# Linear attention of layer 1 moved from the pair sums to the batch norm stage, with 56 scatters there and three strip buffers

**Profiler page.** The page is one execution under the profiler, slowest core; times in us unless marked ns, Lnnn a source line. Parts: engine busy times, 40 slices in busy tenths (PEclk is TensorE's granted clock), DMA queues, the critical chain, the costliest instruction groups (busy, mean ns, idle before and its releaser), DMA issues. The chain is left out here.

```text
span 5149.1 us, 67814 instructions
## 1 busy us (share of the span) xinstructions
PE 4222.7 (82%) x19765; PEld 3145.5 (61%) x19765; DVE 3224.6 (63%) x6298; ACT 2149.5 (42%) x7759; POOL 3126.8 (61%) x2075
## 2 busy tenths in 40 slices
PE   6789689889776788888887788569965999999987
PEld 4567467667563566666666566445532888887565
DVE  7666476576376888888888687631124444444465
ACT  2742463463361566666666587312211222221121
POOL 2013388788787777777775887788864454544100
PEclk9989889999898798888888899679987999999999
DMA  9999832332333888888886445369964656563010
GB/s 310 291 342 329 246 56 38 50 56 35 44 44 65 251 262 265 262 267 265 262 266 209 78 93 108 79 166 293 296 194 138 234 216 242 217 229 111 1 31 25
DMA packets 757965, 896.57 MB, mean 174 GB/s; under 512 B 382199, under 2 KB 617240, under 8 KB 754324
## 3 DMA queue, kind: packets, MB, share of 16 engines
q1 hardware_dynamic: 326870, 611.49, 35.4%
q0 software_dynamic: 411376, 263.90, 23.6%
q10 hardware_dynamic: 19406, 17.44, 1.1%
HBM read 668.25 MB, written 222.64 MB: 173 GB/s over the span
## 5 line engine op out<-in xcount | busy, mean ns | idle before, releaser
L737 POOL DMA_INDIRECT pairs<-REC,FARC x800 | 1688.8, 2111 | 603.1 <-issue 229.3
L1102 PE MATMUL a_pa<-a_VW,identf 128*128 128x260 f32 x1760 | 553.2, 469 | 208.0 <-issue 119.2
L994 POOL DMA_INDIRECT a_KV<-kv_tab,KEYS x556 | 541.0, 973 | 173.3 <-issue 158.8
L1102 PEld LDWEIGHTS a_pa<-a_VW,identf 128*128 128x128 f32 x1760 | 391.5, 234 | 289.9 <-issue 124.9
L2663 DVE TENSOR_TENSOR AIN<-AIN,w_pin 128x512 f32<-128x512 f32 (+1 forms) x325 | 216.4, 666 | 375.4 <-PE w_pin L2700 375.2
L1065 ACT ACTIVATE a_VW<-a_KV,a_VW 128x64 f32<-128x64 f32 x1668 | 407.3, 334 | 2.7
L994 POOL DMA_INDIRECT XN<-kv_tab,KEYS x324 | 314.2, 970 | 98.7 <-issue 93.8
L2708 PE MATMUL w_pout<-XN,w_tT 128*128 128x256 f32 x1250 | 320.1, 380 | 0.0
L2677 ACT ACTIVATE w_tT<-w_pt 128x256 f32<-128x256 f32 (+1 forms) x300 | 117.5, 392 | 456.9 <-PE w_pt L2695 455.2
L2598 POOL TENSOR_TENSOR RES<-RES,REC 128x1600 f32<-128x1600 f32 x52 | 187.8, 3626 | 190.5 <-DMA REC<-pairs 190.2
L2021 PE MATMUL m_bank<-m_VX,m_QK 128*128 128x256 f32 x1200 | 282.7, 392 | 1.9 <-ACT m_QK L1923 1.9
(11 more groups left out here) (662 smaller groups left out, 10067.0 us busy)
## 6 DMA issues: line engine op xcount, KB each, us to landing
pairs<-ZERO SPq DMA_DIRECT2D x32, 5000.0 KB, 45.1
e_W<-in_L_ffn_w SPq DMA_DIRECT2D x192, 512.0 KB, 5.7
REC<-pairs SPq DMA_DIRECT2D x100, 800.0 KB, 8.0
RES<-pairs SPq DMA_DIRECT2D x13, 3200.0 KB
HB<-pairs SPq DMA_DIRECT2D x12, 3200.0 KB
m_crow<-cell_tab SPq DMA_DIRECT2D x71, 488.3 KB
row_tab<-a_arow SPq DMA_DIRECT2D x220, 130.0 KB, 4.4
a_tyb<-ty_tab SPq DMA_DIRECT2D x110, 256.0 KB
```

Source lines behind the costliest of these rows:

```text
L737: pool.indirect_dma_start(self.pairs[half], bass.IndirectOffsetOnAxis(self.FARC[:, i:i + 1].bitcast(I32), 0), self.REC[:, i, 0:4].bitcast( ...
L994: pool.indirect_dma_start(KV[t % UB][:, j, :], None, self.kv_tab, bass.IndirectOffsetOnAxis(self.SIDX[:, t * ROW + j:t * ROW + j + 1], 0)) ...
L1102: last = pe.matmul(sums[t % NA], self.identf[:, :], VW[:, t % NV, e, :, :], start=e == 0, stop=e == ROW - 1)
```

**Starting point.**

| what | us |
|---|---|
| time, median of 3 runs (5135.75 to 5141.38) | 5136.15 |
| profiled execution, its own time | 5150.87 |
| profiled execution, span of the trace | 5149.1 |
| TensorE busy (82% of the span) | 4222.7 |
| VectorE busy (63%) | 3224.6 |
| GpSimd busy (61%) | 3126.8 |
| GpSimd scatters (line 737), 800 of 2.11 us | 1688.8 |
| ScalarE busy (42%) | 2149.5 |

**Task.**

```python
# xn = layernorm(x): the input of both branches of layer 1
# graph branch
mean = jnp.mean(feat, axis=0)
var = jnp.var(feat, axis=0)
h = (feat - mean) * jax.lax.rsqrt(var + EPS) * gamma + beta
feat_in = h @ W_in + b_in
feat_out = h @ W_out + b_out
a_in = jax.ops.segment_sum(feat_in[src] * iw[:, None], dst, num_segments=N)
a_out = jax.ops.segment_sum(feat_out[dst] * ow[:, None], src, num_segments=N)
a = jnp.concatenate((a_in, a_out), axis=1)
xi = a @ W_x2i + b_x2i
hh = h @ W_h2h
...
# linear attention branch, 8 heads of 64
q, k, v = jnp.split(jnp.einsum('bnc,fc->bnf', x, Wqkv), 3, axis=-1)
k = _inst_norm_lastdim(k)
v = _inst_norm_lastdim(v)
dots = jnp.einsum('bhnd,bhne->bhde', k, v)
out = jnp.einsum('bhnd,bhde->bhne', q, dots) / n
out = jnp.einsum('bnf,cf->bnc', out, Wout) + bout
```

**Patch.**

`LinAtt` goes, and its work moves into `batch_norm`, now `prepare`, in a loop over the 25 tiles which also holds the squares for the column variance. The weights are centered per head once, in place of k and v in each tile. K and V stay in PSUM; the dots accumulate in PSUM over all tiles. `pair_sums` keeps the strips alone, written out without a loop, with a third strip buffer `TB` and a second bank for `pout`. Scatters are distributed anew: 2 and 4 fewer in two of the mixer layers, 10 fewer in route (28), 26 fewer in experts (107 where 133 were), and 56 in `prepare` where 14 were.

```diff
-BESIDE = (32, 142, 150, 70)
+BESIDE = (32, 140, 146, 70)
-LAST = 14
+LAST = 56
-class LinAtt:
 ...
-                    self.place_pairs(pool, 38)          # route
+                    self.place_pairs(pool, 28)
 ...
-    def batch_norm(self, HB):
+    def prepare(self, HB, AIN):
 ...
+                    dve.wait_ge(s_lw, 32)
+                    for ch in range(2):
+                        dve.tensor_tensor(LW[:, ch, :], LW[:, ch, :], wide_row, ALU.subtract)
 ...
                     dve.wait_ge(s_sum, 1)
                     dve.tensor_scalar(mean[:, :], psum, 1.0 / N, None, ALU.mult)
-                    for t in range(NT):
-                        dve.tensor_tensor(HB[:, t, :], XN[:, t, :], mean[:, :], ALU.subtract).then_inc(s_cen, 1)
+                    for t in range(NT + 4):
+                        if 3 <= t < NT + 3:
+                            e = t - 3
+                            both = va[:, e % 2, :]
+                            dve.wait_ge(s_ls, e + 1)
+                            dve.tensor_tensor(both[:, 0:LH], both[:, 0:LH], both[:, LH:], ALU.mult)
+                            dve.drain()
+                            dve.reciprocal(both[:, 0:LH], both[:, 0:LH])
+                            dve.drain()
 ...
+                            need(dve, s_dot, e - 1)
+                            dve.tensor_tensor(heads(KH[:, e % 2, :]), heads(pk[e % 3][:, :]), both[:, 0:LH].unsqueeze(2).to_broadcast([P, LH, LD]), ALU.mult).then_inc(s_kn, 1)
+                        if t < NT:
+                            need(dve, s_sq, t - 1)
+                            dve.tensor_tensor(cen[:, t % 2, :], XN[:, t, :], mean[:, :], ALU.subtract).then_inc(s_cen, 1)
+                        if 2 <= t < NT + 2:
+                            e = t - 2
+                            dve.wait_ge(s_sk, e + 1)
+                            dve.tensor_reduce(va[:, e % 2, :], heads(SQ[:, e % 2, :]), AX.X, ALU.add).then_inc(s_va, 1)
 ...
                 @block.scalar
-                    for t in range(NT):
-                        act.wait_ge(s_cen, t + 1)
-                        need(act, s_sq, t - 1)
-                        act.activation(sq[:, t % 2, :], HB[:, t, :], ACT.Square).then_inc(s_sqr, 1)
+                    for t in range(NT + 2):
+                        if t < NT:
+                            act.wait_ge(s_tr, t + 1)
+                            need(act, s_kv, t - 1)
+                            act.activation(rowT[:, t % 2, :, :], chunks(pt[:, 0:D], 2), ACT.Copy).then_inc(s_tt, 1)
+                            act.wait_ge(s_cen, t + 1)
+                            act.activation(cen[:, t % 2, :], cen[:, t % 2, :], ACT.Square).then_inc(s_sqr, 1)
+                        if 1 <= t <= NT:
+                            e = t - 1
+                            act.wait_ge(s_kv, e + 1)
+                            need(act, s_va, e - 1)
+                            act.activation(SQ[:, e % 2, 0:LI], pk[e % 3][:, :], ACT.Square)
+                            act.activation(SQ[:, e % 2, LI:], pv[e % 2][:, :], ACT.Square).then_inc(s_sk, 1)
+                            need(act, s_dot, e - 3)
+                            act.activation(VV[:, e % 4, :], pv[e % 2][:, :], ACT.Copy).then_inc(s_vc, 1)
+                        if 2 <= t:
+                            act.wait_ge(s_va, t - 1)
+                            act.activation(va[:, t % 2, :], va[:, t % 2, :], ACT.Sqrt, scale=1.0 / LD, bias=self.eps[:, :]).then_inc(s_ls, 1)
 ...
                 @block.tensor
+                    for t in range(NT + 4):
+                        if t < NT:
+                            need(pe, s_tt, t)
+                            for ch in range(2):
+                                last = pe.transpose(pt[:, half(ch)], XN[:, t, half(ch)], self.identf[:, :])
+                            last.then_inc(s_tr, 1)
+                        if t >= 4:
+                            e = t - 4
+                            pe.wait_ge(s_kn, e + 1)
+                            pe.wait_ge(s_vc, e + 1)
+                            for f in range(LC):
+                                last = pe.matmul(pd[:, half(f)], KH[:, e % 2, half(f)], VV[:, e % 4, half(f)], start=e == 0 and f == 0, stop=e == NT - 1 and f == LC - 1)
+                            last.then_inc(s_dot, 1)
+                        if t < NT:
+                            rows = slice(0, TAIL if t == NT - 1 else P)
+                            pe.wait_ge(s_sqr, t + 1)
+                            pe.matmul(pvar, self.ones[rows, :], cen[rows, t % 2, :], start=t == 0, stop=t == NT - 1).then_inc(s_sq, 1)
+                        if 1 <= t <= NT:
+                            e = t - 1
 ...
+                            for j, into in enumerate((pk[e % 3], pv[e % 2])):
+                                for ch in range(2):
+                                    last = pe.matmul(into[:, :], rowT[:, e % 2, ch, :], LW[:, ch, j * LI:(j + 1) * LI], start=ch == 0, stop=ch == 1)
+                            last.then_inc(s_kv, 1)
 ...
     def pair_sums(self, HB, AIN, AOUT):
+            places = (RES, HB, TB)
                 @block.sync
-                        if t > 1:
-                            sp.wait_ge(s_in, NG * (t - 1))
-                            sp.wait_ge(s_tr, NQ * (t - 1))
-                        self.load_strip(sp, t, (RES, HB)[t % 2])
+                        need(sp, s_in, NG * (t - 2))
+                        need(sp, s_tr, NQ * (t - 2))
+                        self.load_strip(sp, t, places[t % 3])
 ...
                 @block.tensor
-                            L.on_pe(pe, t, v)
-                    both(pe, strip)
-                    L.finish_pe(pe)
```

More of the change, by code:

```diff
@@ L2433, in _ @@
                     steps(dve, NT, NU, 0, step)
-    def batch_norm(self, HB):
+    def prepare(self, HB, AIN):
         nc, a, XN = self.nc, self.a, self.XN
         n = self.sem
-        s_w, s_in, s_st, s_rt, s_xn, s_sum, s_cen, s_sqr, s_sq, s_var, s_sd, s_row, s_col, s_q, s_p, s_pr, s_g, s_ge, s_bz = (n(f"b_{x}") for x in (
-            "w", "in", "st", "rt", "xn", "sum", "cen", "sqr", "sq", "var", "sd", "row", "col", "q", "p", "pr", "g", "ge", "bz"))
+        s_w, s_in, s_st, s_rt, s_xn, s_sum, s_cen, s_sqr, s_sq, s_sd, s_row, s_col, s_q, s_p, s_pr, s_g, s_ge, s_bz = (n(f"b_{x}") for x in (
+            "w", "in", "st", "rt", "xn", "sum", "cen", "sqr", "sq", "sd", "row", "col", "q", "p", "pr", "g", "ge", "bz"))
+        s_lw, s_lo, s_lc, s_bo, s_tr, s_tt, s_kv, s_vc, s_sk, s_va, s_ls, s_kn, s_dot, s_bd, s_cd, s_ct, s_ctt, s_m, s_ms, s_m2, s_wq = (n(f"l_{x}") for x in (
+            "w", "o", "c", "bo", "tr", "tt", "kv", "vc", "sk", "va", "ls", "kn", "dot", "bd", "cd", "ct", "ctt", "m", "ms", "m2", "wq"))
@@ L2442, in batch_norm @@
         s_park, s_land = n("b_park"), n("b_land")
-        self.s_whole, self.s_part, self.s_sum = self.soft_sems("w_x", 2), self.soft_sems("w_c", 2), self.soft_sems("w_sum", 1)[0]
+        self.s_whole, self.s_part, self.s_sum = self.soft_sems("w_x", 3), self.soft_sems("w_c", 2), self.soft_sems("w_sum", 1)[0]
         G, SROW, TROW, XC = self.G, self.SROW, self.TROW, self.XC
+        LH, LD = 8, 64
+        LI, LC = LH * LD, LH * LD // P
         with ExitStack() as c:
             sb = lambda name, shape, dt=F32: self.sb(c, "b_" + name, shape, dt)
-            pb = lambda name, shape, dt=F32: self.pb(c, "b_" + name, shape, dt)
-            WT, WX, WH = sb("WT", [P, 2, 2, D]), sb("WX", [P, 4, 2 * D]), sb("WH", [P, 2, 2 * D])
-            PR, Q = sb("PR", [P, 4, 2 * D]), sb("Q", [P, 2, D])
-            bcol, bz, bx, last_one = sb("bcol", [P, 2, 2]), sb("bz", [P, 2, 2, P]), sb("bx", [1, 2 * D]), sb("last_one", [1, P])
+            room, more = (x[:, :, :].rearrange("p t d -> p (t d)") for x in (AIN, HB))
+            WX, PR = (room[:, j * 2048:(j + 1) * 2048].rearrange("p (c f) -> p c f", c=4) for j in range(2))
+            WH, WT = room[:, 4096:5120].rearrange("p (c f) -> p c f", c=2), room[:, 5120:6144].rearrange("p (c j f) -> p c j f", c=2, j=2)
+            LW = more[:, 0:2048].rearrange("p (c f) -> p c f", c=2)
+            Wq, WoT, M = (more[:, 2048 + j * 1024:3072 + j * 1024].rearrange("p (c n) -> p c n", c=LC) for j in range(3))
+            CD, CDT = (more[:, 5120 + j * 512:5632 + j * 512].rearrange("p (c n) -> p c n", c=LC) for j in range(2))
+            KH, VV, SQ = sb("KH", [P, 2, LI]), sb("VV", [P, 4, LI]), sb("SQ", [P, 2, 2 * LI])
+            wide_row = SQ[:, 0, :]
+            rowT, cen = sb("rowT", [P, 2, 2, P]), sb("cen", [P, 2, D])
+            va, wm, wq, bo, bd = sb("va", [P, 2, 2 * LH]), sb("wm", [P, 2, 2 * LH]), sb("wq", [P, LC]), sb("bo", [P, D]), sb("bd", [P, P])
+            Q, bcol, bz = sb("Q", [P, 2, D]), sb("bcol", [P, 2, 2]), sb("bz", [P, 2, 2, P])
+            bx, last_one = sb("bx", [1, 2 * D]), sb("last_one", [1, P])
@@ L2451, in batch_norm @@
             vec, col, low = sb("vec", [P, 2, D]), sb("col", [P, 4]), sb("low", [P, 1])
```

(210 more changed lines are left out.)

230 lines of the change are left out of this document (18 added, 212 removed).

**Forecast.** The prediction took TensorE to bound the pair sums, a ring of waits the new stage, and GpSimd the experts: 5136 - 130 + 187 - 23 = 5170 us, range 5115 to 5215, slower with chance 0.73.

**After the run.** Slower: a run takes 0.61% more time than it did.

| what | before | after |
|---|---|---|
| time, median of 10 runs, us | 5138.76 (5122.72 to 5150.91) | 5169.78 (5162.24 to 5180.4) |
| ratio to before, 95% interval | | 1.0061 (1.0047 to 1.0076) |
| profiled execution, span of its trace, us | 5149.1 | 5165.6 |
| from the first instruction to route, us | 3299.7 | 3275.7 |
| route, us | 97.9 | 95.6 |

The stages are cut at the start of their first instruction of a kind: the load of `r_gw`, the first gather of `e_XS`, that of `c_Y`, the table load or first weight load, the first transpose of the pair sums, the first of the gates. The kernel became slower by 0.61%, 31 us. The stage with the linear attention grew by 212 us, the pair sums gave back 134, the experts 36.

A forecast was written before the change was run, and what follows sets the result against it.

The forecast's parts named there:

- this ring: Batch norm stage: TensorE, ScalarE and VectorE wait on each other in turn; 8.2 us per turn, 205 us for 25 tiles.
- the way to a faster kernel: New stage: the ring overlaps, TensorE's own 5.3 us per tile count; stage 75 us shorter, time 5095 us.
- Pair sums, 130 us gained: Pair sums without linear attention: 24.5 us per strip, 25 strips 613 us, with start and end some 625 us.
- how much the third buffer carries: Pair sums: loads every 24.5 us, 212 GB/s becoming some 256, which the third buffer should carry.
- New stage, 187 us more: Batch norm stage with the moved linear attention: about 273 us where it took 86.
- The 30 us ahead of the loop: New stage: 30 us ahead of the ring until the mean is known.
- the 35 to 40: New stage: 35 to 40 us behind the ring, for blocks and closing products.
- 25 turns of 8.2 us: New stage: 3.6 us of products, three PSUM reads of 0.6 us, an estimated 2.8 us for the rest; 205 us.
- the clock as a way to a slower kernel: New stage: TensorE's granted clock falls in the ring's gaps, as in the batch norm (0.78); time up to 5220 us.
- Experts, 20 us gained: Experts: GpSimd sets the pace over 389 us; with 26 scatters fewer TensorE and the DMA take over, 20 us gained.
- Mixer and route, 3 us gained: Mixer and route: fewer scatters there bring 3 us.
- The 56 scatters are hidden: New stage: 56 scatters, some 2.4 us each, 134 us, and strip 0 behind them fit beside the ring.

**Why the prediction was right, and where its terms were off.**

The change made the kernel 31 us slower (5138.8 to 5169.8 us, ratio 1.0061, 1.0047 to 1.0076); forecast were 5170 us and slower. The mechanism was right, but that the total came out so close is luck: by stages, the new stage cost 25 us more than forecast, and the other stages together gave back 26 us more.

The main cause of the loss is the order of TensorE's instructions in the new stage. In each turn TensorE waits for the centered square of tile t before it multiplies K and V of tile t-1; ScalarE can only then read those and take the root; VectorE waits for that root before it centers tile t+1. So the stage grew from 87.9 to 300.1 us, while the pair sums and the experts gave back 170. The forecast read this ring from the diff, and it is shown: with the products of K and V put ahead of that wait, and nothing else changed, the stage fell from 300 to 204.5 us, the turn from between 8.0 and 9.7 us to 4.98, and the kernel to a ratio of 0.990 to the kernel before, 83 us below the changed one. The forecast also named the way to a faster kernel, a ring that overlaps, so that TensorE's own work of 5.3 us per tile counts. The reordered kernel does just that, at 4.98 us per tile; the changed kernel doesn't. Of the 96 us between the two stages some 25 can be put down to the clock, by the run with products put into the gap (below); the rest, an estimate of 70 us, is the ring at full clock.

- **Pair sums, 130 us gained: 134** (754.4 to 620.2 us). The forecast took the 1.96 us per two columns that the last strip of the kernel before showed without the attention as the pace of all strips, and that held. It left open how much the third buffer carries: with two buffers the stage took 652 us, so 32 us came from the buffer and 102 from the rest of the change there, above all the products that left.
- **New stage, 187 us more: 212.** The 30 us ahead of the loop came true, and the 42 us behind its last products are slightly above the 35 to 40. Between them the forecast put 25 turns of 8.2 us, 205 us, and the trace shows 228. The mis-sized term is this turn of the ring. At the full clock it takes 8.0, but in 17 of the 25 turns the products of K and V took some 5.3 us in place of 3.6, and the granted clock over the stage was 0.85. With five unused products put into TensorE's gap in 21 of the turns the granted clock in the loop stayed at 0.98, most turns at 8.0, and the stage lost 25.5 us. The forecast named the clock as a way to a slower kernel and left it out of the sum.
- **One turn of 14.6 us** falls in the 15 us in which GpSimd adds up strip 0, the first of the 25 strips. There VectorE's centering took 3.67 us in place of 0.42 (last section). This was not in the sum. A turn of 10.1 us just ahead of it ended before GpSimd began.
- **Experts, 20 us gained: 36** (426.0 to 390.5 us). That GpSimd paces them was right: with all scatters put back the stage took 424 us, against 389 in three kernels with 26 fewer. The forecast had read the stage wrong: it took a window of 389 us for the whole of it, and from the first gather to the combine it is 426. TensorE's waits for gathered rows fell from 42 to 11 us, which is most of the gain.
- **Mixer and route, 3 us gained: about 9,** 6 ahead of route and 2.4 in it, by the run with all scatters put back. The two profiled executions, before and after, differ by 24 us ahead of route; most of that is not the change's, as only 6 us stand between the run with the scatters put back and three kernels with the new placement. These are single executions, so the 6 us are rough.
- **The 56 scatters are hidden** behind the ring, as forecast: with 42 of them back in earlier stages the stage took 300.4 us, as long as with them.

Sum by stage: 212 - 134 - 36 - 9 = 33 us, against 31 by the ratio of the medians.

The fall of the clock can be seen in one turn of the changed kernel, cut into the gap, the slow first part of its products, and the rest (windows; the number behind the engines is the granted clock):

```profile
3929.00:3932.40 3.40, 0.63 (x4) 0.49 (x3) 2.40 (x5) 1.50 (x5) 2.89 (x2) 1.00 0.12 1
3932.44:3935.84 3.40, 3.40 (x6) 1.35 (x5) 0.07 (x1) 0.00 (x0) 3.04 (x2) 0.50 0.27 4
3935.84:3937.70 1.86, 1.86 (x7) 0.85 (x6) 0.00 (x0) 0.00 (x0) 1.55 (x2) 1.00 0.09 1
```

In the gap TensorE is busy only 0.63 us; the products then begin at the lower level, 1.2 GHz (0.50), and end at 2.4 GHz (1.00). The Trainium skill, "TensorE: Matmul & The Clock Gate", section "HAM oscillation — how this bites in real kernels", describes a loop in which a wait in each turn, there for a DMA, lets the clock fall and the next products start slow. As a remedy it names a loop order that keeps TensorE busy. The traces agree: inside the loop the granted clock was 0.86 with the gap, 0.98 with the gap filled, and 1.00 in the order that has no gap. They differ in one thing: there every turn starts slow, here 17 of 25, and why eight didn't isn't shown.

**What to carry to other kernels.**

When work is merged into a software pipeline, follow one turn through all engines: if every engine's next step waits for the previous engine's last one, the turn is the sum of their times, however low each one's busy share is, and the cure is to move the instruction that waits behind the ones that others wait for. Look also at what a gap of some microseconds per turn does to TensorE's clock. And size a further buffer by a run with one fewer: here 102 of 134 us didn't need it.

**What the runs showed of the hardware.**

While GpSimd adds up strip 0 of the pair sums, some of VectorE's operations stretch to the end of the addition that GpSimd is at: those with both inputs in SBUF, and small copies within SBUF. Timeline of the kernel after:

```profile
3986.75 1.34 DVE L2323 TENSOR_TENSOR b_va<-b_va 128x8 f32<-128x8 f32 x1 [7.04 <-ACT b_va L2410]
...
3988.88 7.26 POOL L2521 TENSOR_TENSOR RES<-RES,REC 128x1600 f32<-128x1600 f32 x2 [0.82 <-DMA REC<-pairs]
3989.04 3.67 DVE L2334 TENSOR_TENSOR b_cen<-XN,b_mean 128x256 f32<-128x256 f32 x1
3992.63 1.21 DVE L2338 TENSOR_REDUCE b_va<-b_SQ 128x16 f32<-128x1024 f32 x1
```

The centering takes 3.67 us where it takes 0.42 elsewhere, and ends when the first of GpSimd's two additions has had its 3.6 us; the factors, eight numbers per row, take 1.34 us where they take 0.17. The reduction right behind takes its usual 1.21 us beside the second addition. The Trainium skill, "SBUF — State Buffer", section "Who interferes with whom", says that a `tensor_tensor` with both inputs in SBUF contends with GpSimd's reads, and that `tensor_reduce` on trn2 never does. This trace agrees on both. Scatters beside the same centering left it at 0.42 us.

Copies with a single input stretch too, as the run with the products of K and V ahead of the wait shows:

```profile
4016.84 7.10 POOL L2521 TENSOR_TENSOR RES<-RES,REC 128x1600 f32<-128x1600 f32 x2 [14.13 <-DMA REC<-pairs]
4017.19 3.25 DVE L2341 COPY b_bz<-b_bcol 128x4 f32<-128x4 f32 x1
...
4020.62 3.34 DVE L2347 COPY b_wq<-HB 128x4 f32<-128x4 f32 x1
```

In the changed kernel, where GpSimd is idle by then, the same two copies take 0.16 and 0.17 us. The scaling of K, which reads one input from PSUM, took its usual 0.69 us beside the second pair of additions of this run.
